# A decoder layer: gate and up weights loaded plainly, the row order applied to the transposed down weights through DRAM

## The edit

Gate and up weights are loaded by plain DMAs from SyncE's queue, as one run of 1408 rows in 11 full tiles (tile 5 holds the last gate rows and the first up rows). The index is applied to the down weights instead: their transposed rows are copied to `qwdT_file`, stored by index to a DRAM scratch with 6 indirect DMAs issued by GpSimd (between the second norm's inverse deviation of half 0 and the third's), and read back plainly into `qwdT`; the first `down` waits for that. GpSimd scales the down weights, which VectorE did. VectorE takes the gate maxima before it rounds the down weights and the up maxima before the first softmax sums; the up weights are rounded as 5 tiles, not 6.

```diff
-        wgu_sb = sb("wgu_sb", [P, 2, FT, HID])
+        wgu_sb = sb("wgu_sb", [P, WT, HID])
...
+        w_big = sb("w_big", [P, WT, HID], BF16)
+        wd_big = w_big[:, 0:FT, :].rearrange("p t i -> p (t i)")[:, 0:KC * FF].rearrange("p (t i) -> p t i", t=KC)
...
+        qwdT_file = sb("qwdT_file", [P, FT, HID], BF16)
+        qwdT_dram = nc.dram_tensor("down_rows", [FF, HID], BF16).ap()
...
+            whole = (FT - 1) * P
+            sp.dma_start(wgu_sb[:, 0:FT - 1, :], w_gate[0:whole, :].rearrange("(t p) i -> p t i", p=P)).then_inc(wgu_in[0], 16)
+            sp.dma_start(wgu_sb[0:FLAST, FT - 1, :], w_gate[whole:FF, :]).then_inc(wgu_in[0], 16)
+            sp.dma_start(wgu_sb[FLAST:P, FT - 1, :], w_up[0:UP_FIRST, :]).then_inc(wgu_in[0], 16)
...
+            sp.dma_start(wgu_sb[:, FT:WT, :], w_up[UP_FIRST:FF, :].rearrange("(t p) i -> p t i", p=P)).then_inc(wgu_in[1], 16)
...
+            sp.wait_ge(qwdT_stored, 16 * FT)
+            sp.wait_ge(tails_ready, 3)
+            sp.dma_start(qwdT[:, 0:FT - 1, :], qwdT_dram[0:whole, :].rearrange("(t p) o -> p t o", p=P)).then_inc(qwdT_in, 16)
+            sp.dma_start(qwdT[0:FLAST, FT - 1, :], qwdT_dram[whole:FF, :]).then_inc(qwdT_in, 16)
...
-            gp.wait_ge(idx_in, 32)
-            gp.wait_ge(tails_ready, 2)
-            for a, w in enumerate((w_gate, w_up)):
-                for t in range(FT):
-                    n = P if t < FT - 1 else FLAST
-                    gp.indirect_dma_start(
-                        wgu_sb[0:n, a, t, :], None, w,
-                        bass.IndirectOffsetOnAxis(ap=idx_sb[0:n, t:t + 1], axis=0),
-                    ).then_inc(wgu_in[a], 16)
-                    if a == 0 and t == 1:
-                        normalise(1)
-                if a == 0:
-                    gp.wait_ge(wproj_in, 16)
-                    for t in range(KC):
-                        gp.tensor_copy(wproj_ord[:, t, :].rearrange("p (h g d) -> p h g d", g=KVH, h=QPK),
-                                       wproj_sb[:, t, :].rearrange("p (g h d) -> p h g d", g=KVH, h=QPK)
-                                       ).then_inc(wproj_ordered, 1)
-            gp.memset(qt[:, :, FF:FPAD], 0.0).then_inc(tails_ready, 1)
+            gp.wait_ge(w_scale_ready, 1)
+            for t in range(KC):
+                i = WT + t
+                gp.tensor_scalar(wd_val[:, t, :], wd_sb[:, t, :], w_inv[:, i:i + 1], 1.0, ALU.mult, ALU.mult
+                                 ).then_inc(wd_over_scale, 1)
+            normalise(1)
+            gp.wait_ge(wproj_in, 16)
+            for t in range(KC):
+                gp.tensor_copy(wproj_ord[:, t, :].rearrange("p (h g d) -> p h g d", g=KVH, h=QPK),
+                               wproj_sb[:, t, :].rearrange("p (g h d) -> p h g d", g=KVH, h=QPK)
+                               ).then_inc(wproj_ordered, 1)
...
+            def file_down_rows():
+                gp.wait_ge(idx_in, 32)
                 for t in range(FT):
-                    i = a * FT + t
-                    gp.wait_ge(w_big_ready, i + 1)
-                    gp.tensor_scalar(wgu_sb[:, a, t, :], wgu_sb[:, a, t, :], w_inv[:, i:i + 1], 1.0,
-                                     ALU.mult, ALU.mult).then_inc(w_val_ready, 1)
+                    if t % 3 == 0:
+                        gp.wait_ge(qwT_out, t // 3 + 1)
+                    n = P if t < FT - 1 else FLAST
+                    gp.indirect_dma_start(
+                        qwdT_dram, bass.IndirectOffsetOnAxis(ap=idx_sb[0:n, t:t + 1], axis=0),
+                        qwdT_file[0:n, t, :], None,
+                    ).then_inc(qwdT_stored, 16)
...
             over_scale(0)
             over_scale(1)
             inverse_deviation(1, 0, veps2_ready, rstd2_ready)
+            file_down_rows()
             inverse_deviation(2, 0, veps3_ready, rstd3_ready)
             z_over_scale(0)
...
-                    for t in range(FT):
-                        rows = P if t < FT - 1 else FLAST
-                        last = pe.transpose(b[:, t * P:t * P + rows],
-                                            qgu[0:rows, a, t * HID + c * P:t * HID + (c + 1) * P],
-                                            identb[0:rows, 0:rows])
+                    for i in range(FT - 1, WT) if a else range(FT):
+                        lo, hi = (0, P) if i != FT - 1 else ((FLAST, P) if a else (0, FLAST))
+                        row = i * P + lo - a * FF
+                        last = pe.transpose(b[:, row:row + hi - lo], qgu[lo:hi, i, c * P:(c + 1) * P],
+                                            identb[lo:hi, lo:hi])
...
             def down(n):
                 pe.wait_ge(qtT_out, n + 1)
+                if n == 0:
+                    pe.wait_ge(qwdT_in, 32)
...
-                copy(qwdT[:, 3 * u:3 * u + 3, :],
+                copy(qwdT_file[:, 3 * u:3 * u + 3, :],
...
             def gate_up_maxima(a):
-                dve.wait_ge(wgu_in[a], 16 * FT)
-                return v.tensor_reduce(w_max[:, a * FT:(a + 1) * FT], wgu_sb[:, a], AX.X, ALU.max,
+                dve.wait_ge(wgu_in[a], 16 if a else 48)
+                tiles = slice(*W_TILES[a])
+                return v.tensor_reduce(w_max[:, tiles], wgu_sb[:, tiles, :], AX.X, ALU.max,
                                        apply_absolute_value=True)
             def down_weights():
                 for t in range(KC):
                     dve.wait_ge(wd_in[t], 16)
-                    last = v.tensor_reduce(w_max[:, 2 * FT + t:2 * FT + t + 1], wd_sb[:, t, :], AX.X, ALU.max,
+                    last = v.tensor_reduce(w_max[:, WT + t:WT + t + 1], wd_sb[:, t, :], AX.X, ALU.max,
                                            apply_absolute_value=True)
                 step(last)
-                weight_scales(2 * FT, 2 * FT + KC)
+                weight_scales(WT, WT + KC)
                 statistics(0, 1)
-                for t in range(KC):
-                    i = 2 * FT + t
-                    v.tensor_scalar(wd_val[:, t, :], wd_sb[:, t, :], w_inv[:, i:i + 1], 1.0, ALU.mult, ALU.mult
-                                    ).then_inc(wd_over_scale, 1)
+                gate_up_maxima(0).then_inc(dve_step, 1)
+                steps[0] += 1
...
-            def up_sum(k):
-                dve.wait_ge(w_big_ready, 2 * FT)
-                dve.wait_ge(w_val_ready, 2 * FT)
-                cols = slice(k * FT // 2 * HID, (k + 1) * FT // 2 * HID)
-                val = wgu_sb[:, 1].rearrange("p t i -> p (t i)")[:, cols]
-                v.scalar_tensor_tensor(val, w_big[:, 1, cols], M_LEAST, val, ALU.max, ALU.add).then_inc(up_step, 1)
+            def up_sum():
+                dve.wait_ge(w_big_ready, WT)
+                dve.wait_ge(w_val_ready, WT)
+                val = wgu_sb[:, FT:WT, :]
+                v.scalar_tensor_tensor(val, w_big[:, FT:WT, :], M_LEAST, val, ALU.max, ALU.add).then_inc(up_step, 1)
             def up_difference():
-                dve.wait_ge(up_step, 2)
-                v.scalar_tensor_tensor(qgu[:, 1, :], w_big[:, 1, :], M_LEAST,
-                                       wgu_sb[:, 1].rearrange("p t i -> p (t i)"),
+                dve.wait_ge(up_step, 1)
+                v.scalar_tensor_tensor(qgu[:, FT:WT, :], w_big[:, FT:WT, :], M_LEAST, wgu_sb[:, FT:WT, :],
...
             statistics(0, 0)
             down_weights()
             query_key(0)
+            step(gate_up_maxima(1))
             probabilities(0)
             weighted_values(0, (1, 2, 3))
             negate_maxima(range(SEQ))
-            gate_up_maxima(0)
-            step(gate_up_maxima(1))
+            weight_scales(0, WT)
             context_sums()
...
-            up_sum(0)
-            up_sum(1)
+            up_sum()
             up_difference()
```

More of the change, by code:

```diff
@@ L32, in decoder_layer_kernel @@
     FPAD = FT * P
+    WT = 2 * FF // P
+    W_TILES = [(0, FT), (FT, WT)]
+    UP_FIRST = P - FLAST
     FH = FF // 2
@@ L105, in decoder_layer_kernel @@
         idx_sb = sb("idx_sb", [P, FT], I32)
-        wgu_sb = sb("wgu_sb", [P, 2, FT, HID])
+        wgu_sb = sb("wgu_sb", [P, WT, HID])
         wd_sb = sb("wd_sb", [P, KC, FF])
[L108 to L113, removed]
+        w_max = sb("w_max", [P, WT + KC])
+        w_scale = sb("w_scale", [P, WT + KC])
+        w_inv = sb("w_inv", [P, WT + KC])
+        w_inv_big = sb("w_inv_big", [P, WT + KC])
+        w_big = sb("w_big", [P, WT, HID], BF16)
+        wd_big = w_big[:, 0:FT, :].rearrange("p t i -> p (t i)")[:, 0:KC * FF].rearrange("p (t i) -> p t i", t=KC)
         wd_val = sb("wd_val", [P, KC, FF])[:, :, :]
-        qgu = sb("qgu", [P, 2, FT * HID], BF16)
+        qgu = sb("qgu", [P, WT, HID], BF16)
         qwd = sb("qwd", [P, KC, FPAD], BF16)
@@ L118, in decoder_layer_kernel @@
         qwdT = sb("qwdT", [P, FT, HID], BF16)
+        qwdT_file = sb("qwdT_file", [P, FT, HID], BF16)
+        qwdT_dram = nc.dram_tensor("down_rows", [FF, HID], BF16).ap()
         w_row = sb("w_row", [P, P])
```

(61 more changed lines are left out.)

## The computation

```python
def _qlinear(qx, scale_x, scale, W, idx, out_idx=None):
    Wr = W[:, idx]
    w_scale = jnp.max(jnp.abs(Wr), axis=1, keepdims=True) / FP8_MAX
    qw = _fp8(Wr / w_scale)
    y = qx * scale_x @ (qw * w_scale).T * scale
    if out_idx is not None:
        y = y[:, out_idx]
    return y
...
g = _qlinear(qx, sx, sc, w_gate, up_reorder_index, out_idx=down_reorder_index)
u = _qlinear(qx, sx, sc, w_up, up_reorder_index, out_idx=down_reorder_index)
t = jax.nn.silu(g) * u
qt, st, sct = _reorder_quantize_x(t, down_reorder_index)
y = _qlinear(qt, st, sct, w_down, down_reorder_index)
...
x = x + attention(layernorm(x))
x = x + cross_attention(layernorm(x), ctx_1024)
x = x + ffn(layernorm(x))
```

## Where the time went without the edit

| | |
|---|---|
| time, median of 3 runs | 126.74 us (126.62 to 127.0) |
| profiled execution, its own time | 126.47 us |
| its span | 124.7 us |
| busy: DVE (VectorE) | 109.4 us, 88% |
| busy: PE (TensorE) | 94.0 us, 75% |
| busy: ACT (ScalarE) | 78.7 us, 63% |
| busy: POOL (GpSimd) | 64.8 us, 52% |
| mean DMA rate | 52 GB/s |

### Its profile

The page is one execution under the profiler, slowest core; times in us unless marked ns, Lnnn a source line. Parts: engine busy times, 40 slices in busy tenths (PEclk is TensorE's granted clock), DMA queues, the critical chain, the costliest instruction groups (busy, mean ns, idle before and its releaser), DMA issues.

```text
span 124.7 us, 1748 instructions
## 1 busy us (share of the span) xinstructions
PE 94.0 (75%) x525; PEld 68.5 (55%) x525; DVE 109.4 (88%) x222; ACT 78.7 (63%) x167; POOL 64.8 (52%) x95
## 2 busy tenths in 40 slices
PE   3828999999999989999968834055487185866980
PEld 3727657479968958998735522032334143443950
DVE  0569699899799999999798899999989999999972
ACT  4056678657649989275897183983296759547740
POOL 7077898877269960076706801929208538252200
PEclk9995599999999999999999999555558975555599
DMA  3999102232200026000000000000000110111012
GB/s 84 264 380 294 53 0 75 75 89 84 63 3 3 0 66 212 3 0 0 0 0 5 0 0 0 0 0 0 3 0 0 42 42 0 42 47 42 3 42 84
DMA packets 6549, 6.54 MB, mean 52 GB/s; under 512 B 1566, under 2 KB 5676, under 8 KB 6540
## 3 DMA queue, kind: packets, MB, share of 16 engines
q1 hardware_dynamic: 5260, 4.99, 13.1%
q0 software_dynamic: 544, 1.44, 3.9%
q10 hardware_dynamic: 736, 0.00, 0.3%
HBM read 5.38 MB, written 1.06 MB: 52 GB/s over the span
## 4 chain that ended last, share of the span: by engine, by line
PE 25%; DVE 23%; POOL 20%; issue 14%; ACT 13%; DMA 3%; SPq 0%; DVEq 0%; ACTq 0%; POOLq 0%
POOL x_sb L338 5%; POOL wgu_sb L303 5%; PE bank L487 4%; ACT w_big L703 4%; DVE stats L939 4%; PE bank L415 4%; PE bank L402 3%; DMA x_sb<-in_x_dram 3%; POOL area L355 3%; PE bank L536 3%; DVE t_sb L1123 3%; PE bank L439 3%; PE bank L603 3%; DVE x_sb L1099 2%; DVE x_sb L1078 2%
## 5 line engine op out<-in xcount | busy, mean ns | idle before, releaser
L355 POOL TENSOR_TENSOR area<-area,wsb_gu 128x352 f32<-128x352 f32 x16 | 16.0, 1023 | 12.7 <-DVE qt L1155 6.4
L487 PE MATMUL bank<-qguT,qxT 128*128 128x352 bf16 x64 | 15.8, 389 | 3.7 <-DVE x_sb L1078 2.7
L293 POOL TENSOR_TENSOR rstd<-veps,neg_half 128x4 f32<-128x4 f32 x4 | 5.5, 1378 | 19.3 <-DVE veps L955 19.2
L536 PE MATMUL bank<-qwdT,qtT 128*128 128x256 bf16 x48 | 9.6, 357 | 6.0 <-ACT qtT L700 6.0
L703 ACT ACTIVATE t_big<-t_sb,t_inv 128x704 bf16<-128x704 f32 x8 | 7.0, 881 | 10.6 <-DVE t_inv L1140 10.6
L939 DVE BATCH_NORM_STATS2 stats<-x_sb 128x6 f32<-128x256 f32 x24 | 8.6, 415 | 4.7 <-DMA x_sb<-in_x_dram 4.6
L487 PEld LDWEIGHTS bank<-qguT,qxT 128*128 128x128 bf16 x64 | 7.0, 117 | 9.2 <-DVE x_sb L1078 3.1
L525 PE MATMUL bank<-identb,qt 128*128 128x128 bf16 x48 | 5.9, 283 | 7.9 <-DVE qt L1155 7.9
L402 PE MATMUL bank<-wqkvT,z1T 128*128 128x384 f32 (+1 forms) x32 | 11.3, 512 | 0.0
L536 PEld LDWEIGHTS bank<-qwdT,qtT 128*128 128x128 bf16 x48 | 5.1, 122 | 9.8 <-ACT qtT L700 8.4
L525 PEld LDWEIGHTS bank<-identb,qt 128*128 128x128 bf16 x48 | 4.1, 124 | 11.4 <-issue 6.2
(11 more groups left out here) (128 smaller groups left out, 255.6 us busy)
## 6 DMA issues: line engine op xcount, KB each, us to landing
out_dram<-x_sb SPq DMA_DIRECT2D x8, 128.0 KB, 1.7
wd_sb<-in_L_ffn_w_down_dram SPq DMA_DIRECT2D x2, 352.0 KB, 5.7
wsb_gu<-scale_rows SPq DMA_DIRECT2D x2, 352.0 KB, 3.7
x_sb<-in_x_dram SPq DMA_DIRECT2D x2, 256.0 KB, 3.7
x_sb<-in_x_dram SPq DMA_DIRECT2D x1, 512.0 KB, 6.9
ctx_sb<-in_ctx_dram SPq DMA_DIRECT2D x1, 512.0 KB, 8.2
wqkv_sb<-n_L_attn_weight_qkv_dram SPq DMA_DIRECT2D x1, 384.0 KB, 5.1
wproj_sb<-_L_attn_weight_proj_dram SPq DMA_DIRECT2D x1, 256.0 KB, 4.6
```

What stands on the lines that cost most here:

```text
L355: gp.tensor_tensor(sg[:, n % 2, cols], sg[:, n % 2, cols], wsb_gu[:, 1, cols], ALU.mult).then_inc(sg_scaled, 1)
L487: last = pe.matmul(bank[FFN_BANKS[k][a]][:, 0:FH], qxT[:, n, c, :], qguT[:, c, a, k * FH:(k + 1) * FH], start=(c == 0), stop=(c == KC - 1))
L536: last = pe.matmul(bank[b][:, 0:HID], qtT[:, n % 2, t, :], qwdT[:, t, :], start=(t == 0), stop=(t == FT - 1))
```

## On the chip

Run time went up by 1.5%.

The changed kernel takes 128.56 us (median of 4, 128.17 to 129.68) against 126.87 us before (median of 4): a ratio of 1.0148, 95% interval 1.0082 to 1.0215. It is slower by 1.7 us by the medians. The ratios of this document compare all executions of two kernels and not their two medians, so they differ a little from the quotient of the medians.

The account below looks back on a forecast made before the run. It took TensorE's gapless work, ScalarE's copies and a full VectorE to limit the early gain, then VectorE's wait for the power behind the stores; -0.9 + 0.8 + 0.4 = +0.3 us gave 127.0 us, range 125.5 to 129.2.

Parts of the forecast that it names:

- The gathers taken away free little: Before 45 us: 12 gathers cost GpSimd about 15 us, little on the path; 0.15 + 0.4 booked, perhaps 0.3 us through.
- The gains add up to 0.9 us: Up to the scaled activations: perhaps 0.3 us from before 50 us, 0.3 us each from up-weight sum and difference.
- VectorE waits for the third norm's power: Ahead of the up weights: they start at 57.6 us or later, against 56.8 us without the stores, +0.8 us.
- The price of the stores: Six indexed stores on GpSimd, ending near 56.4 us at best: +0.8 us by the power, +0.4 us by held-up issues.
- collisions with VectorE's rounding: At GpSimd's stores: rounding instructions may hold up the issues, adding 0 to 2.5 us; 0.4 us taken.
- Reading the stored rows back costs nothing: Before the first down product near 80 us: the read-back lands long before it; no time booked.
- It carries to the end: From the scaled activations on: the sum of +0.3 us stays, since the feed-forward stage starts from them.

## Afterwards

### Why the time came out at the slow side of the range

The kernel became 1.7 us slower (128.56 against 126.87 us), and the main cause is the six indexed stores that GpSimd issues between the two powers of the norms (its instructions that give the inverse deviations of the second and the third norm). With the stores issued plainly from SyncE's queue instead, and so without the permutation, but all else of the change kept, the kernel took 125.86 us: the stores on GpSimd cost 2.7 us, and the rest of the change gains 1.1 us on the kernel before (127.00 us in that series of runs). The forecast was 127.0 us, in a range from 125.5 to 129.2 us, with slower as the likeliest of the three outcomes.

- **The gathers taken away free little. Right.** GpSimd's busy time fell from 64.8 to 57.5 us and the span did not follow. VectorE was through with its activation maxima and their scales 0.31 us earlier (56.66 against 56.97 us), where 0.3 us was forecast. Counted from ScalarE's copy of the keys and values near 36 us, the way to this point took 21.26 us before, and 20.89 to 20.91 us in the changed kernel and in three variants of it: a gain of 0.36 us, as the shorter run of ScalarE's large copies was to give. The rest of the freed time met TensorE, which is busy almost without a gap from 12 to 44 us in both traces: VectorE's saved time turned into waits for ScalarE's copies of TensorE's keys and values (0.72 and 0.33 us near 36 us) and for the softmax of the context (1.23 us near 34 us), whose exponentials began 1.4 us later than before (30.32 against 28.93 us), as VectorE now took the up maxima ahead of the maxima that they need. Ahead of that, a wait of 0.84 us for weight rows that were complete at 12.8 us took back some of what the scaling moved to GpSimd had freed; the forecast did not have it.
- **The gains add up to 0.9 us. Right in size:** 1.1 us by the medians without the stores. The trace bears out the parts only roughly: 0.36 us ahead of the up weights as above, and 0.5 us where 0.6 us was booked for their sum and difference (1.48 and 1.65 us against 1.82 and 1.83 us).
- **VectorE waits for the third norm's power, which stands behind the stores in GpSimd's order, before it rounds the up weights. Right in mechanism.** The wait is 2.67 us long and ends at 59.51 us, when the power is there. With the power issued after the third store that wait is gone, and the kernel took 127.14 us.
- **The price of the stores: 0.8 us for the late power and 0.4 us for collisions with VectorE's rounding. This is the step that failed.** It measured 2.7 us. The up rounding (VectorE's sum and difference that round the up weights) was to start at 57.6 us plus a part of the collisions; it started at 60.34 us. That difference of 2.7 us (by chance the same number as the cost) has three parts in the trace (rounded). First, the first store started at 49.97 us, not 48.8 us (1.2 us). About 0.3 us of this was misread: ScalarE's first copy of the transposed down weights ended at 49.12 us, and by the row of the kernel before (two copies in 1.49 us from 48.53 us) it could not end by 48.8 us. Second, the fourth store, which starts beside VectorE's second rounding instruction of the gate weights, took 1.88 us, not 0.96 us (0.9 us). Third, VectorE's small `z_scale` took 0.90 us where it takes 0.15 us alone (0.7 us), beside the first of the scaled activations, which GpSimd had begun 0.05 us ahead of it; the forecast had no such term. Against the kernel with the stores off GpSimd, the up rounding starts 3.2 us later (60.34 against 57.15 us), the activations' rounding 2.2 us later (63.42 against 61.25 us, as VectorE no longer has to wait 0.93 us for the scaled activations), and the span is 2.6 us longer (126.7 against 124.1 us).
- **How the 2.7 us divide.** About half is the place of the power: 1.4 us came back (127.14 us) with the power issued after the third store. The other half stays as long as all six stores stand ahead of the three scaled activations in GpSimd's order: VectorE then waits 2.35 us for them, though a part of it lies behind the rounding (see the clock below). Moving only VectorE's `z_scale` behind the up rounding gave 127.72 us, 0.8 us back, with the up rounding now beside the last store and the power; that this is less than the 1.4 us is not certain, as the intervals of the two ratios overlap.
- **Reading the stored rows back costs nothing. Right.** The two loads were issued by 60.6 us and landed within 3 us; the first down product came at 85.2 us.
- **It carries to the end. Right, with an addition.** From the start of the activations' rounding to the end of the span it takes 63.0 us before and 63.3 us after. The addition is TensorE's clock. Its work for the up weights comes late, so it idles 1.86 us ahead of 63.64 us, and the clock granted for the first matmuls of the feed-forward network falls to 0.50 (from 66.5 to 69.5 us). Its cost was not measured by itself, but six traces, one execution of each kernel, allow an estimate. Three have a clock of 1.00 from 60 to 73 us and take 62.96, 62.85 and 62.89 us for that last part (the kernel before, the one with the stores off GpSimd, the one with VectorE's `z_scale` later). The three in which it falls take 63.28, 63.41 and 63.87 us (the changed kernel, the one with the power after the third store, the one with the gate sum moved). So about 0.4 us of the changed kernel's 2.7 us may be this; the estimate is rough, as the clock falls later on too in all six. The granted clock over fixed stretches, TensorE's rows of the kernel after, then of the kernel with the stores off GpSimd (columns: busy us and instructions, granted clock, DMA share, GB/s):

```profile
61.00:64.00 3.00, 1.14 (x14) 1.00 0.34 101
64.00:66.30 2.30, 1.29 (x17) 1.00 0.00 0
66.30:69.50 3.20, 3.13 (x16) 0.53 0.00 0
```

```profile
61.00:64.00 3.00, 2.49 (x26) 1.00 0.00 0
64.00:66.30 2.30, 1.36 (x12) 1.00 0.00 0
66.30:69.50 3.20, 3.17 (x18) 1.00 0.02 5
```

0.53 is close to the lower level, 1.2 of 2.4 GHz. The kernel before has 1.00 there. In the kernel after, TensorE was busy 1.14 us of the three from 61 to 64 us, in the other 2.49 us. The Trainium skill, "TensorE: Matmul & The Clock Gate", Part 1, says that this clock is gated by how busy the engine has recently been; these two kernels agree. The rows do not settle when it falls: with the power after the third store TensorE was busy 1.81 us in this stretch and the clock fell, with `z_scale` later 1.74 us and it stayed at 1.00.

On the collisions, the Trainium skill, "SBUF — State Buffer", section "Who interferes with whom", says that a VectorE instruction with two inputs in SBUF contends with a GpSimd instruction that reads SBUF. This case agrees in its numbers: the stores take their indices from an SBUF tile (`idx_sb`), and those that began beside a rounding instruction with two SBUF inputs took 1.5 to 1.9 us (1.16 us where that instruction had only 0.4 us left), against 0.96 us for the second store, which ran beside VectorE's statistics with one input. Whether it is the reading of the indices that is held up, no run here separates.

Left open: the first store starts 0.85 us after the end of ScalarE's copy that it waits for (49.12 us), while the later ones start 0.3 us after the one ahead. Moving VectorE's rounding sum away from that moment did not change it. In every trace it also starts 0.16 us after the end of ScalarE's second copy (49.81 us here), for which the program does not let it wait; no run tells the two apart.

### What to carry to other kernels

Work that is moved to a slack engine is priced by what stands behind it in that engine's order, not by the engine's busy share: here GpSimd was 52% busy, and six issues, 8.4 us with their gaps, in front of a power of 1 us and the scaled activations cost 2.7 us. Before moving it, list each result that the engine owes to others after that point, and who waits in order for it; then put the results that are due first ahead of the moved work. Some of GpSimd's instructions also took twice as long or more here beside VectorE's two-input instructions, so price them by a row that shows such a neighbour.

### What the runs showed of the hardware

- An indexed DMA issue of GpSimd, 0.96 us when undisturbed, that starts while a VectorE rounding instruction with two SBUF inputs runs ends 0.8 us after that instruction's end: 0.78 to 0.85 us for seven issues in four kernels, which took 1.16 to 1.89 us. One that started 0.2 to 0.6 us ahead of the VectorE instruction took 0.96 to 1.03 us.
- It goes the other way too: VectorE's `z_scale` of 128x4 elements took 0.90, 0.92 and 0.46 us in three kernels in which GpSimd's scaled activations (0.47 us each when undisturbed) had begun 0.02 to 0.05 us ahead, and 0.15 us otherwise. In the changed kernel the first scaled activation itself took 1.77 us.
- In the changed kernel TensorE's granted clock fell to 0.50 for 3 us of matmuls, 2.9 us after an idle stretch of 1.86 us, and the rest of the kernel took about 0.4 us longer than in traces without the fall (an estimate from one execution each).
